# Splitting the expert weights at the head of the expert block, with another table of places for the dense stages

**Profile.** The page is one execution under the profiler, slowest core; times in us unless marked ns, Lnnn a source line. Parts: engine busy times, 40 slices in busy tenths (PEclk is TensorE's granted clock), DMA queues, the critical chain, the costliest instruction groups (busy, mean ns, idle before and its releaser), DMA issues. The chain is left out here.

```text
span 4151.8 us, 48913 instructions
## 1 busy us (share of the span) xinstructions
PE 3821.5 (92%) x15543; PEld 2298.5 (55%) x15543; DVE 3386.0 (82%) x4528; ACT 2644.3 (64%) x4226; POOL 2628.1 (63%) x1601
## 2 busy tenths in 40 slices
PE   6779898999898999999999999999979889999999
PEld 3444554455454545554545454555544468888887
DVE  6898989899899899898989899999998055555554
ACT  4667686777777776867776867677764333334333
POOL 1888878887878797878788888888786300000000
PEclk8789999999999999999999999999989989999999
DMA  5122222222222222221222222222222741111111
GB/s 186 44 71 68 88 81 80 73 89 64 89 70 90 96 64 94 68 89 64 90 68 83 79 87 73 87 67 89 73 78 89 275 161 41 41 40 40 40 40 36
DMA packets 152359, 336.80 MB, mean 81 GB/s; under 512 B 15900, under 2 KB 16284, under 8 KB 151620
## 3 DMA queue, kind: packets, MB, share of 16 engines
q1 hardware_dynamic: 142240, 291.18, 21.6%
q0 software_dynamic: 9136, 38.43, 2.5%
q10 hardware_dynamic: 756, 4.44, 0.3%
HBM read 298.80 MB, written 35.19 MB: 80 GB/s over the span
## 5 line engine op out<-in xcount | busy, mean ns | idle before, releaser
L609 POOL TENSOR_TENSOR vv<-big,bb 128x1536 f32<-128x1536 f32 x512 | 1768.2, 3454 | 554.5 <-DVE hh L679 448.6
L679 DVE TENSOR_TENSOR_SCAN hh<-bank,vv 128x512 f32<-128x512 f32 x1536 | 1851.4, 1213 | 144.5 <-ACT bank L651 90.3
L651 ACT ACTIVATE bank<-big,a_neg 128x512 f32<-128x512 f32 x1536 | 1044.0, 689 | 676.1 <-DVE hh L679 669.1
L747 PEld LDWEIGHTS bank<-ident,hh 128*128 128x128 f32 x6144 | 767.3, 147 | 1070.1 <-DVE yy L721 513.0
L747 PE MATMUL bank<-ident,hh 128*128 128x128 f32 x6144 | 1038.4, 291 | 243.3 <-DVE yy L721 151.6
L721 DVE SCALAR_TENSOR_TENSOR yy<-bank,ct,yy 128x384 f32<-128x384 f32 x1760 | 1033.6, 600 | 111.5 <-PE bank L747 106.5
L898 PE MATMUL bank<-hid,wring 128*128 128x512 f32 x1152 | 554.5, 599 | 5.9 <-ACT hid L882 5.9
L867 PE MATMUL bank<-tt,wring 128*128 128x512 f32 x1152 | 554.9, 594 | 1.5 <-issue 1.5
L1949 POOL DMA_DIRECT2D out<-xb x16 | 12.0, 753 | 834.8 <-DVE xb L1944 834.8
L1900 ACT ACTIVATE big<-bank,vv 128x512 f32<-128x512 f32 x180 | 123.9, 688 | 365.4 <-PE bank L1808 365.3
L1004 PE MATMUL bank<-xn,w_in 128*128 128x512 f32 x576 | 281.2, 604 | 2.2 <-DVE xn L992 2.2
(11 more groups left out here) (203 smaller groups left out, 4805.4 us busy)
## 6 DMA issues: line engine op xcount, KB each, us to landing
bb<-b_rows SPq DMA_DIRECT2D x512, 256.0 KB, 3.3
wring<-in_w_m SPq DMA_DIRECT2D x192, 384.0 KB, 3.1
xn<-in_x SPq DMA_DIRECT2D x16, 768.0 KB, 4.7
xr<-in_x SPq DMA_DIRECT2D x16, 768.0 KB, 6.2
x_scratch<-xr SPq DMA_DIRECT2D x16, 768.0 KB, 5.1
xb<-x_scratch SPq DMA_DIRECT2D x16, 768.0 KB, 4.5
out<-xb POOLq DMA_DIRECT2D x16, 768.0 KB, 3.9
big<-in_x SPq DMA_DIRECT2D x14, 768.0 KB, 4.5
```

What stands on the lines that cost most here:

```text
L609: product = eng.tensor_tensor(vv[:, k % 2, :, :], wu[:, js, :], bb[:, k % NBB:k % NBB + 1, :].to_broadcast([P, G3, T]), ALU.mult)
L651: e_da.inc_by(eng.activation(da[t % NDA][:, :], dt[:, j, :], ACT.Exp, scale=a_neg[:, j, n:n + 1]))
L679: e_scan.inc_by(eng.tensor_tensor_scan(hh[:, k % 2, i, :], da[(G3 * k + i) % NDA][:, :], vv[:, k % 2, i, :], 0.0, ALU.mult, ALU.add))
L747: ins = eng.transpose(ht[c % NHT][:, i * P:(i + 1) * P], hh[:, k % 2, i, c * P:(c + 1) * P], ident[:, :])
```

**Timings so far.**

- median of 3 executions: 4151.98 us (4151.21 to 4154.17)
- the profiled execution, its own time: 4153.58 us
- its span, first to last instruction: 4151.8 us
- mean granted TensorE clock: 0.956 of full speed
- busy: PE, DVE, ACT, POOL: 92%, 82%, 64%, 63%
- layer 0 with its steps 0 to 15: to about 3205 us
- step 16: about 3205 to 3333 us
- layer 1: 3333.9 us to the end

**Computes.**

```python
t = layernorm(gn(x)); xm, z = split(t @ in_proj_w.T)
xc = silu(conv3(xm)); dt, B, C = split(xc @ x_proj_w.T); dt = softplus(dt @ dt_proj_w.T + b)
h = exp(dt * A) * h + (dt * xc) * B          # 16 states, along the 1024 positions
y = (sum_n C[n] * h[n] + xc * D) * silu(z)
x = x + mlp(y @ out_proj_w.T)
scores = softmax(gn(x) @ gate_w + gate_b); top_w = softmax(top2(scores))
hdn = relu(w1[e] @ gn(x) + b1[e]); y[e] = w2[e] @ hdn + b2[e]
x = x + sum_e coef[e] * y[e]
```

**Modification.** Two things change. The split of the expert weights moves: the raw weights are now loaded behind all half images of step 16, the DRAM tensor of parts is gone, and at the head of layer 1 ACT rounds four pieces before the last image's statistics and four after the first `normalise`, while POOL subtracts the eight low parts; the readers wait for these. And the table of places changes: pads, lags, `BURST_QUOTA` 1 to 4, and `SPREAD_MASK` 10310 to 10566, which adds state 8 to those whose chunk 3 is read by ACT.

```diff
-ORDER = ("Y3 Y4 Y5 pad:3:0:0 pad:5:0:12 DT3 GN0 pad:5:19:7 O0 DT4 DT5 O1 O2 MU0 M1.0 M1.1 "
+ORDER = ("Y3 Y4 pad:3:0:0 Y5 pad:5:3:11 DT3 GN0 pad:5:19:8 O0 DT4 DT5 O1 O2 MU0 M1.0 M1.1 M1.2 "
...
-LAGS = {"Y.dve": 1, "Y.pool": 1, "Z.act": 4, "O.act": 3, "M1.act": 0, "M2.dve": 1, "MU.dve": 1,
+LAGS = {"Y.dve": 1, "Y.pool": 2, "Z.act": 4, "O.act": 1, "M1.act": 0, "M2.dve": 1, "MU.dve": 1,
...
-SPLIT_FROM = 10
...
-BURST_QUOTA = 1
-SPREAD_MASK = 10310
+BURST_QUOTA = 4
+SPREAD_MASK = 10566
...
@@ step @@
-            if n == NU and name == "act":
-                for q in range(2 * E):
-                    at[SPLIT_FROM + q].append(expert_high(q))
...
@@ end of layer 0, POOL @@
-                for i, (tile, src) in enumerate(consts.weights):
-                    eng.dma_start(tile, src).then_inc(s_eraw[i], 16)
-                gate_load(eng, range(0, 4))
-                for q in range(2 * E):
-                    gate_load(eng, range(4 + q, 5 + q))
-                    expert_low(eng, q)
-                gate_load(eng, range(4 + 2 * E, EARLY * HALVES))
-                for part in s_est:
-                    eng.wait_ge(part, 16 * E)
+                gate_load(eng)
+                for tile, src in consts.weights:
+                    eng.dma_start(tile, src).then_inc(s_const, 16)
+                eng.wait_ge(s_const, 16 * len(consts.weights))
...
@@ normalise, DVE @@
+                if isinstance(b, int) and b == 0:
+                    eng.wait_ge(s_wlo, 2 if h == 0 else E)
...
@@ gate_sync: no load_weights; both halves of the first image are loaded ahead of it @@
+        def split_pool(eng):
+            for i in range(2):
+                for e in range(E):
+                    eng.wait_ge(s_split, E * i + e + 1)
+                    eng.tensor_tensor(w_lo[i][:, e, :, :], w_raw[i][:, e, :, :],
+                                      w_hi[i][:, e, :, :].bitcast(F32),
+                                      ALU.subtract).then_inc(s_wlo, 1)
+        def split_act(eng, i):
+            for e in range(E):
+                eng.activation(w_hi[i][:, e, :, :], w_raw[i][:, e, :, :],
+                               ACT.Copy).then_inc(s_split, 1)
...
@@ first_relu @@
+            if m == 0 and e:
+                eng.wait_ge(s_wlo, (E, E, 2 * E, 2 * E)[e])
...
@@ first_mm @@
-                eng.wait_ge(s_w[e], 32)
+                eng.wait_ge(s_wlo, e + 1)
...
@@ gate_act @@
+            split_act(eng, 0)
             gate.stats(last, psum[4], act=eng, ac=(s_act, 0), pc=(s_pe, 0))
             normalise(eng, "act", 0, 0)
+            split_act(eng, 1)
```

More of the change, by code:

```diff
@@ L171, in build @@
         gate = Gate(consts, st1, eps)
-        layer0(nc, a, sem, psum, ident, st1, gn0, eps, x_d, x1_d, b_d, we_d, big, vv, consts, gate)
-        layer1(nc, a, sem, psum, ident, eps, x1_d, w_d, we_d, out_d, consts, big, gate)
+        layer0(nc, a, sem, psum, ident, st1, gn0, eps, x_d, x1_d, b_d, big, vv, consts, gate)
+        layer1(nc, a, sem, psum, ident, eps, x1_d, w_d, out_d, consts, big, gate)
 class Experts:
@@ L364, in group_stats, with layer0 @@
             act.activation(gn[:, :, :, 1], var_ps, ACT.Sqrt, bias=eps[:, 0:1]).then_inc(ac[0], 1)
-def layer0(nc, a, sem, psum, ident, st1, gn0, eps, x_d, x1_d, b_d, we_d, big, vv, consts,
-           gate):
+def layer0(nc, a, sem, psum, ident, st1, gn0, eps, x_d, x1_d, b_d, big, vv, consts, gate):
     with ExitStack() as ctx:
@@ L1361, in gate_marks, with gate_load @@
             return {k: (gv.sem, v) for k, v in gv.at.items()}
[L1363 to L1369, removed]
+        def gate_load(eng):
+            e_zp.wait(eng, Unit(NB - 1, 1))
+            e_op.wait(eng, Unit(NB - 1, 0))
+            e_st.wait(eng, Unit(EARLY - 1, 1))
+            for n in range(EARLY * HALVES):
                 if n >= 4:
@@ L1470, in with_gate @@
                         yield ("post", "G", n, None)
[L1472 to L1480, removed]
-        e_hi = [hh[:, i, :, :].rearrange("p k t -> p (k t)")[:, 0:KC * C] for i in range(2)]
-        e_lo = [wide(bb), wide(sp)]
[L1484 to L1487, removed]
-                if q % E == 0:
-                    eng.wait_ge(s_eraw[q // E], 16)
-                if q >= 2:
-                    eng.wait_ge(s_est[q % 2], 16 * (q // 2))
-                    eng.wait_ge(s_elo, q - 1)
-                eng.activation(e_hi[q % 2].bitcast(F32R), e_raw[q], ACT.Copy).then_inc(s_ehi, 1)
-            return act
-        def expert_low(eng, q):
-            eng.wait_ge(s_ehi, q + 1)
-            eng.dma_start(we_d[q, 0], e_hi[q % 2]).then_inc(s_est[q % 2], 16)
-            if q >= 2:
-                eng.wait_ge(s_est[2 + q % 2], 16 * (q // 2))
-            eng.tensor_tensor(e_lo[q % 2].bitcast(F32R), e_raw[q], e_hi[q % 2],
-                              ALU.subtract).then_inc(s_elo, 1)
-            eng.wait_ge(s_elo, q + 1)
-            eng.dma_start(we_d[q, 1], e_lo[q % 2]).then_inc(s_est[2 + q % 2], 16)
         def parts_of(f, eng):
@@ L1687, in program @@
                 step(eng, name, n)
+        s_const = sem("layer1_constants")
         with nc.Block() as block:
@@ L1726, in _, with layer1 @@
                 program(eng, "pe")
-def layer1(nc, a, sem, psum, ident, eps, x1_d, w_d, we_d, out_d, consts, big, gate):
+def layer1(nc, a, sem, psum, ident, eps, x1_d, w_d, out_d, consts, big, gate):
     with ExitStack() as ctx:
@@ L1732, in sb @@
             return ctx.enter_context(nc.sbuf_tensor(name, shape, dtype))
+        w_raw = [consts.w1, consts.w2]
         w_hi = [sb(f"we{i}_hi", [P, E, KC, C], F32R) for i in range(2)]
@@ L1783, in layer1 @@
         glp, gtp = psum[4:6], psum[6:8]
-        s_w = [sem(f"expert_w{q}") for q in range(2 * E)]
+        s_wlo = sem("b3_split_low")
         def ev(name, per_unit, step=1):
@@ L1885, in body @@
                     if begun:
+                        eng.wait_ge(s_wlo, 2 * E)
                         eng.wait_ge(*gate_marks()["b2k"])
@@ L2037, in gate_sync @@
         def gate_sync(eng):
-            def load_weights(q):
-                for part, dst in enumerate((w_hi, w_lo)):
-                    eng.dma_start(dst[q // E][:, q % E, :, :].rearrange("p k c -> p (k c)")
-                                  .bitcast(F32), we_d[q, part]).then_inc(s_w[q], 16)
-            load_x1(eng, 0, 0)
-            load_weights(0)
             for h in range(HALVES):
                 eng.dma_start(last_x[h], x1_d[EARLY, :, :, h * T:(h + 1) * T]).then_inc(s_x[h], 16)
-            for q in range(1, E):
-                load_weights(q)
-            load_x1(eng, 0, 1)
-            for q in range(E, 2 * E):
-                load_weights(q)
             eng.wait_ge(*gate_marks()["twt"])
@@ L2143, in _ @@
             def _(eng):
+                for h in range(HALVES):
+                    load_x1(eng, 0, h)
                 gate_sync(eng)
@@ L2148, in _ @@
             def _(eng):
+                split_pool(eng)
                 program(eng, "store")
```

9 lines of the change are left out of this document (4 added, 5 removed), and 23 rows, old and new, of tables (LAGS, ORDER).

**Predicted.** DVE was taken to bound steps 2 to 15, and ACT's waits for stores to hold PE in step 16. Step 16 -17.8, head -0.4 and layer 0 -7.2 sum to -25.4 us: 4127 against the median, range 4115 to 4140.

**Effect.** Faster: a run takes 0.51% less time than it did.

The changed kernel takes 4133.27 us (median of 5, 4131.44 to 4134.61) against 4151.98 for the kernel before (median of 5): a ratio of 0.9949, with a 95% interval from 0.9936 to 0.9962. It is faster by 18.7 us, or 0.5%. The forecast was 4127, so 25 us faster, with 4115 to 4140 as its range. The profiled execution has a span of 4129.8 us against 4151.8.

A forecast was written before the change was run, and what follows sets the result against it.

The forecast's parts named there:

- rival 1: Layer 0 gives nothing: slot 25's 0.79 us is lost again where the next scans wait; 4134 us, chance 0.2.
- Step 16, -17.8: In step 16 both PE waits for ACT go and M2 stages run undisturbed, so M1.6 starts 17.8 us earlier.
- The cover of the raw weights: Step 16: raw weights load behind the last half image in some 13 us, with some 20 us to spare.
- Slot 25, -0.79 a step: Steps 0 to 15, slot 25: without DVE's read the two scans start 0.79 us earlier, -12.6 us over 16 steps.
- Slot 9, 0: Steps 0 to 15, slot 9: scans already wait 0.40 us for ACT, so the read leaving DVE gains 0.
- POOL's add at slot 13, +0.47 in odd steps: The 1.00 us add delays slot 14's carry and scan; half is absorbed, +3.8 us over eight odd steps.
- Y5 behind chunk 1, +1.6: Slot 0, odd steps: Y5's three transposes behind chunk 1 delay DVE's L802 by 0.2 us, +1.6 in all.
- The head of layer 1, -0.4: Start of layer 1: new ACT roundings and POOL low parts delay nothing, PE's 0.45 us wait goes; bounds -0.5 and +5.
- By this nobody stretches anybody: Head of layer 1: POOL's like rates beside idle and busy DVE (2.28, 2.25 ns a column) mean DVE's durations stay.
- The third rival: Head of layer 1: POOL's second low part or DVE's two-input operations come late, up to +5, 4132 us; chance 0.08.

**Why the forecast held, and where it failed.**

The result lies in the range, and the forecast by its own signs was wrong in one place: the stretch from the barrier to the first products was to be at most 1 us longer, and it is 3.5 longer. The number is no proof of the rest. It lies 0.3 us outside the forecast's own range of 4121 to 4133, and rival 1, whose mechanism did not occur, gave 4134.

**Step 16, -17.8: right, with some luck.** The stretch became 18.7 us where 18.6 was worked out. Building it from undisturbed pieces of the same step was worth 6 us over counting the two waits. The cover of the raw weights held; no wait for them shows. But the stretch before, 36.5 us, was read from one trace, and the two other traces with the old split have it 2.6 and 4.7 shorter. The early part of the step, with the constants' wait and the clock around it, was taken as fixed, and it moved by +0.9.

**Slot 25, -0.79 a step: right**, 0.80 measured in steps 1 to 14, and 12.0 us in all where 12.6 was forecast. **Slot 9, 0: right**, but for a fuller reason than I had: the order costs a microsecond there that the missing read takes away again.

**POOL's add at slot 13, +0.47 in odd steps: right**, +0.51 measured, by the mechanism named (a wait of 0.91 for the carry, part of it absorbed at slot 15's read).

**Y5 behind chunk 1, +1.6: nothing shows.** Slot 0 of odd steps has 4.03 us in both traces.

**The head of layer 1, -0.4: wrong.** It is +3.5 to the first product and 3.6 to 5.0 to the first hidden one. The step that failed is "By this nobody stretches anybody, and I leave DVE's durations as they are". I compared POOL's rate beside a busy and an idle DVE, and from that judged DVE's. POOL indeed nearly keeps its rate; it is DVE that stands still, and its two stops make the square root 4.7 us late. The gain that the term did count, loads of weights that are gone, was 1.2 rather than 0.4 to 0.5. And the busy DVE of layer 0 was the wrong witness: its scans and reads take one input from a PSUM bank. In the trace before, between 400 and 3000 us, 1205 reads start while a POOL operation runs and 256 do not, and all take 0.59 to 0.62 us.

The Trainium skill (GPSIMD Engine Reference, section Specifications) names two conditions for contention, and two SBUF inputs are one of them. The traces agree with it: operations of DVE with one input (L1934 and L1936 beside POOL, 0.42 and 0.55 us, as long as before the change), or with one of two in PSUM (L289, 0.17 us each beside POOL), are not touched. The other condition, a 2-port performance mode, was not tested. The third rival, at a chance of 0.08, came true in one of its two halves: DVE's operations came late, and POOL's pieces did not grow. It gave 4132, and the result is 4133.27; its +5 for the head is over the 3.5 at the first product, and the upper end of what shows at the first hidden one.

**The sum.** Between the two profiled executions -25.4 was forecast. The places that were forecast gave -16.9 (step 16) - 12.0 (slot 25) + 3.4 (slots 14 and 15 of odd steps) + 3.5 (head) = -22.0, and the spans differ by 22.0. The medians differ by 18.7 alone: the profiled execution before lies 1.6 above its median, and the one after 1.8 below. This scatter the forecast did not have. Slot 3 is a place where the traces show such a scatter, 1.2 to 3 us a step; how much of these 3.4 us is its doing is not shown.

**To carry to other kernels.**

Look at what a moved operation shares with its new neighbours, not only at its queue: POOL's long subtractions stopped a chain of tiny DVE operations for 2.5 us each, and gave back about a fifth of the gain. Cutting them short or holding them back moved the stop to the next such operation; doing the work on DVE, in its own wait, removed it. Change one bit at a time: of a table with a hundred numbers, one bit of the mask did all that could be measured. And do not take a stretch with a lowered clock in it from one trace: one stretch with nearly the same waits of PE took 53, 55 and 58 us in three traces.

**What the runs showed of the hardware.**

- A DVE operation with both inputs in SBUF, issued while a POOL tensor-tensor operation on SBUF runs, is done only when that POOL operation has ended: 2.46 and 2.54 us beside pieces of 2.6, 0.92 beside pieces of 1.0, 0.17 without. It ends 0.02 to 0.10 us behind POOL's with 3 or 4 columns, 0.13 with 64 and 0.28 with 256.
- POOL loses little. A piece takes 2.6 us beside the small operations (10.35 for four in a row); a piece that begins while a held DVE operation of 256 columns is still at work takes 2.85 or 2.86 us instead of 2.66.
- A subtraction of 1152 float32 columns takes 1.3 us on DVE and 2.6 on POOL.
- In a stretch in which PE has gaps its granted clock falls (means of 0.73 and 0.56, or 0.60, in slots 1 and 2 of the two views above), and in slot 3 of a step it was at 1.00 in some executions and not in others. In this kernel that alone is 1.2 to 3 us each time, in 13 of 16 steps of one profiled execution and in none of another.
